# Own tiles for the last transposed columns and a chunk ring of four in a two-layer triangle kernel

**Trace summary.** The page is one execution under the profiler, slowest core; times in us unless marked ns, Lnnn a source line. Parts: engine busy times, 40 slices in busy tenths (PEclk is TensorE's granted clock), DMA queues, the critical chain, the costliest instruction groups (busy, mean ns, idle before and its releaser), DMA issues.

```text
span 953.1 us, 25571 instructions
## 1 busy us (share of the span) xinstructions
PE 808.2 (85%) x9308; PEld 774.6 (81%) x9308; DVE 730.7 (77%) x2122; ACT 633.0 (66%) x881; POOL 531.4 (56%) x428
## 2 busy tenths in 40 slices
PE   3765555778799999989999998999999999989776
PEld 2654455777698999879998998899989899989775
DVE  6899999696499949993779998519960898079796
ACT  4899998767377447753567776546753776257775
POOL 4558999575166407640774444306760667068776
PEclk9799999899899999999999999999999999999999
DMA  4236666559799439978666688848981797886686
GB/s 122 68 89 175 180 178 178 177 180 396 247 278 325 147 99 292 314 211 320 216 208 199 212 260 307 298 133 253 291 265 37 228 301 248 294 267 221 208 274 199
DMA packets 154451, 211.92 MB, mean 222 GB/s; under 512 B 10712, under 2 KB 92888, under 8 KB 152280
## 3 DMA queue, kind: packets, MB, share of 16 engines
q1 hardware_dynamic: 153464, 210.18, 69.5%
q10 hardware_dynamic: 864, 0.12, 0.1%
HBM read 126.37 MB, written 83.89 MB: 221 GB/s over the span
## 4 chain that ended last, share of the span: by engine, by line
PE 44%; DVE 22%; issue 11%; DMA 9%; ACT 7%; POOL 3%; SPq 3%; DVEq 0%; POOLq 0%; ACTq 0%
PE bank L1364 18%; PE ps_w L1404 7%; DVE stats L1096 7%; DMA xin<-in_x_dram 4%; PE bank L1344 4%; PE ps_t L1386 4%; PE bank L1345 4%; DVE xc L1184 2%; PE ps_x L1415 2%; DVE rhs L1063 1%; DVE ps_t L1184 1%; DVE split L1191 1%; DMA xin<-x 1%; PE bank L1329 1%; DMA xt<-xt 1%
## 5 line engine op out<-in xcount | busy, mean ns | idle before, releaser
L773 POOL TENSOR_TENSOR rstd<-var,minus_half 128x8 f32<-128x8 f32 x112 | 191.1, 1706 | 273.9 <-DVE var L1157 273.9
L1364 PE MATMUL bank<-rhs,lhs 128*128 128x128 f32 x1536 | 223.4, 277 | 13.6 <-issue 6.5
L1364 PEld LDWEIGHTS bank<-rhs,lhs 128*128 128x128 f32 x1536 | 196.2, 193 | 15.7 <-issue 10.0
L790 POOL TENSOR_TENSOR xc<-xin,stats 128x504 f32<-128x504 f32 x128 | 139.1, 1087 | 52.4 <-DVE split L1191 46.7
L877 ACT ACTIVATE sig<-bank 128x512 f32<-128x512 f32 x192 | 114.6, 609 | 43.3 <-PE bank L1345 35.7
L1415 PE MATMUL ps_x<-ident_b,split 128*128 128x128 bf16 x1024 | 83.2, 227 | 60.9 <-DVE split L1191 35.9
L915 ACT ACTIVATE xt<-ps_x 128x1024 bf16<-128x1024 bf16 x96 | 98.1, 1022 | 41.6 <-PE ps_x L1415 39.8
L1404 PE MATMUL ps_w<-w_out,opair 128*128 128x128 f32 x832 | 115.0, 282 | 12.4 <-ACT opair L899 10.4
L1415 PEld LDWEIGHTS ps_x<-ident_b,split 128*128 128x128 bf16 x1024 | 67.5, 102 | 71.1 <-DVE split L1191 40.8
L1096 DVE BATCH_NORM_STATS2 stats<-xin 128x6 f32<-128x128 f32 x512 | 119.0, 284 | 4.5 <-DMA xin<-in_x_dram 4.2
L1404 PEld LDWEIGHTS ps_w<-w_out,opair 128*128 128x128 f32 x832 | 106.2, 195 | 16.9 <-ACT opair L899 13.8
(11 more groups left out here) (154 smaller groups left out, 2190.0 us busy)
## 6 DMA issues: line engine op xcount, KB each, us to landing
chunk<-xt SPq DMA_DIRECT2D x80, 512.0 KB, 4.6
xin<-in_x_dram SPq DMA_DIRECT2D x128, 256.0 KB, 3.7
xt<-xt SPq DMA_DIRECT2D x64, 512.0 KB, 5.4
x<-xin SPq DMA_DIRECT2D x64, 256.0 KB, 4.7
xin<-x SPq DMA_DIRECT2D x64, 256.0 KB, 4.8
out_dram<-xin SPq DMA_DIRECT2D x64, 256.0 KB, 4.6
spill<-lhs SPq DMA_DIRECT2D x8, 1024.0 KB, 7.6
chunk<-xcol SPq DMA_DIRECT2D x16, 512.0 KB, 4.5
```

The costliest lines, as they stand in the source:

```text
L773: g.tensor_tensor(rstd[:, m % 2], var[:, m % 2], minus_half[:, :], ALU.pow).then_inc(rooted, 1)
L790: g.tensor_tensor(xc[:, h, :, lo:], src[:, :, lo:], stats[:, m % 4, :, 1:2].broadcast_to([P, COLS, C - lo]), ALU.subtract).then_inc(centre ...
L1364: last = mm(bank[:, n], operand_of(q // 4, "lhs", kh)[:, c, :], operand["rhs"][:, kh, c, :], start=kh == 0, stop=kh == HALVES - 1)
```

**Starting point.**

- time, median of 3 runs: 949.88 us (949.59 to 954.75)
- span of the profiled execution: 953.1 us
- TensorE (PE) busy: 808.2 us, 85%
- VectorE (DVE) busy: 730.7 us, 77%
- ScalarE (ACT) busy: 633.0 us, 66%
- GpSimd (POOL) busy: 531.4 us, 56%
- chain that ended last: PE 44%, DVE 22%, issue 11%, DMA 9%, ACT 7%, POOL 3%, SyncE's queue 3%
- chunk loads from `xt`, each 512 KB: 4.6 us from issue to landing (median)
- chunk loads from `xcol`, each 512 KB: 4.5 us
- `xt` stores, each 512 KB: 5.4 us
- x loads in layer 0, each 256 KB: 3.7 us
- HBM traffic: 126.37 MB read, 83.89 MB written

**Reference program.**

```python
# layer 0
z_norm = layer_norm(x, ln_w, ln_b)
a = (z_norm @ W_ap + b_ap) * sigmoid(z_norm @ W_ag + b_ag) * mask
b = (z_norm @ W_bp + b_bp) * sigmoid(z_norm @ W_bg + b_bg) * mask
x = x + (einsum('bikc,bkjc->bijc', a, b) @ W_z + b_z)
# layer 1
n = layer_norm(x, ln1_w, ln1_b)
left  = sigmoid(n @ left1)  * (n @ left2)
right = sigmoid(n @ right1) * (n @ right2)
p = layer_norm(einsum('nsre,nkre->nske', left, right), ln2_w, ln2_b)
out = x + (p @ out_w) * sigmoid(n @ gate)
```

**Modification.** The constructor of the program asks for 2,048 bytes of scratch for GpSimd's dynamic DMA instead of leaving the default. In the memory of each partition the chunk ring has four buffers instead of two. The columns of the last eight z steps rotate through four tiles instead of three: `opair` and three of a new tensor `staged`; `sig` is no longer used for them, and the waits that protected `sig` go. Chunk n is loaded once chunk n-4 has been projected (before: n-2). The first two chunks still wait for the columns staged in their buffers; the next two, whose buffers were never used before, are loaded as soon as their source is stored.

```diff
+CHUNK_RING = 4
+STAGED = 4
...
 def ring_before(n):
-    return n - 2
+    return n - CHUNK_RING
 def ring_uses(n):
-    return (n - DIRECT) // 2 + 1
+    return (n - DIRECT) // CHUNK_RING + 1
...
 def load_tick(n):
     if n < DIRECT + 2:
         return max(stored, TICK_OF[("store", "step", Z_LATE - 1)])
+    if n < DIRECT + CHUNK_RING:
+        return stored
     free = TICK_OF[("project", 2 * LAST_OF[ring_before(n)] + 1)]
     return max(stored, free)
...
-        chunk = sb("chunk", [P, 2, P * GRP], BF16)
+        chunk = sb("chunk", [P, CHUNK_RING, P * GRP], BF16)
+        staged = sb("staged", [P, STAGED - 1, P * COLS], BF16)
...
-        cols_staged += [sig[:, n].rearrange("p c t -> p (c t)").bitcast(BF16) for n in (1, 0)]
-        SIG_STAGED = Z_LATE
+        cols_staged += [staged[:, n] for n in range(STAGED - 1)]
+        OWN_STAGED = Z_LATE
...
-            return cols_staged[(m - SIG_STAGED) % 3]
+            return cols_staged[(m - OWN_STAGED) % STAGED]
...
             def load_chunk(n):
-                dst, landed = chunk[:, n % 2], chunk_landed[n % 2]
+                dst, landed = chunk[:, n % CHUNK_RING], chunk_landed[n % CHUNK_RING]
                 if n < DIRECT + 2:
...
-                else:
+                elif n >= DIRECT + CHUNK_RING:
                     sp.wait_ge(projected, after(2 * LAST_OF[ring_before(n)] + 1))
...
             def gates(h):
-                if h in (64, 65):
-                    act.wait_ge(col_stored[1 + 2 * s], 16 * STEPS // 2)
...
             def turn_out(m):
                 if o == 0:
-                    act.wait_ge(col_stored[2], 16 * STEPS // 2)
+                    act.wait_ge(col_stored[OWN_STAGED % 4], 16 * STEPS // 2)
...
             def col_out(m):
-                if m >= SIG_STAGED:
-                    if m % 3 != SIG_STAGED % 3:
-                        act.wait_ge(made, after(2 * NEEDS[0] - 1))
-                    if m - 3 >= SIG_STAGED:
-                        act.wait_ge(col_stored[(m - 3) % 4], 16 * ((m - 3 - 2 * STEPS) // 4 + 1))
+                if m >= OWN_STAGED:
+                    if m - STAGED >= OWN_STAGED:
+                        act.wait_ge(col_stored[m % 4], 16 * ((m - STAGED - 2 * STEPS) // 4 + 1))
...
-    nc = _bacc.Bacc("TRN2", target_bir_lowering=False, num_devices=1)
+    nc = _bacc.Bacc("TRN2", target_bir_lowering=False, num_devices=1, dynamic_dma_scratch_size=2048)
```

More of the change, by code:

```diff
@@ L410, in triangle_layers @@
         x_stored = [sem(f"x_stored{n}") for n in range(RING)]
-        chunk_landed = [sem(f"chunk_landed{n}") for n in range(2)]
+        chunk_landed = [sem(f"chunk_landed{n}") for n in range(CHUNK_RING)]
         gchunk_landed = [sem(f"gchunk_landed{n}") for n in range(2)]
@@ L484, in col_buffer @@
         def col_buffer(m):
-            if m < SIG_STAGED:
+            if m < OWN_STAGED:
                 return chunk[:, (m // 2) % 2, P * COLS * (m % 2):P * COLS * (m % 2 + 1)]
-            return cols_staged[(m - SIG_STAGED) % 3]
+            return cols_staged[(m - OWN_STAGED) % STAGED]
         sets = [
@@ L1318, in project @@
                     n = LOAD_OF[k]
-                    pe.wait_ge(chunk_landed[n % 2], 16 * ring_uses(n))
-                    buf = chunk[:, n % 2]
+                    pe.wait_ge(chunk_landed[n % CHUNK_RING], 16 * ring_uses(n))
+                    buf = chunk[:, n % CHUNK_RING]
                 pe.wait_ge(made, after(h - 2))
```

**Effect.** Change in run time: -0.38%.

The kernel after takes 948.79 us (median of 20 runs, 943.18 to 955.57); the kernel before, run beside it, 952.13 us (median of 20 runs, 949.32 to 960.35). The ratio is 0.9962, with a 95% interval of 0.9944 to 0.998: faster by 0.38%, or about 3.6 us. The prediction had 5.9 us, and gave the case of less than 0.5% a chance of 0.33.

A forecast was written before the change was run, and what follows sets the result against it. The prediction took the handover from first contraction to x steps as bound by a buffer wait, not arithmetic. Sum: 949.9 - 6.5 (wait) - 1.5 (ring) + 1 (early loads) + 1 (full queues) = 943.9 us; prediction 944.0, range 939.0 to 950.5.

The forecast's parts named there:

- the case of less than 0.5%: Whole kernel: time stays within 0.5% of the kernel before; chance 0.33, against 0.58 for faster and 0.09 for slower.
- the two early chunk loads: Chunks 34 and 35, middle of the first stage: SyncE waits about 5.4 us for a store; 1 us let through.
- the sigmoid's wait for the column's store: First contraction to x steps: sigmoid of half 64 stands 7.2 us, TensorE 6.5 us; removal worth at most 6.5 us.
- the ring: Chunk ring of four: takes TensorE's waits for landing chunks, 1.9 + 0.5 us, of which 1.5 us are counted.
- full queues: At the handover: DMA engines are full, TensorE's next data comes no sooner, so 1 us of the gain is lost.
- the way to a slower kernel: Several handovers: up to four chunk loads together delay x loads, 2 us at four; with SyncE's wait, about 955 us.
- The reserve for GpSimd: GpSimd's DMA scratch: not used by the queue of the chunks, so given nothing.
- The gain of the handover: Behind the handover TensorE is busy 49.65 of 53 us, so time won there should stay won.

**Why the prediction was wrong.**

The measured outcome is 0.38% faster (948.79 against 952.13 us, ratio 0.9962, 0.9944 to 0.998), where 0.62% was forecast. Of the 4.8 us between the 944.0 us forecast and the 948.79 us measured, 2.2 us are the base: the sum started from 949.9 us, the median of three runs, and 20 runs of the same kernel gave 952.13 us. The main cause of the gain is that two waits of nearly equal length at the handover from the first contraction to the x steps, 6.5 and 6.6 us, were removed together, worth 8.6 and 8.5 us in the two traces of the kernel. The main cause of the shortfall is that SyncE's new wait and the 1 MB of loads behind it held back an x load, worth 4.2 and 3.6 us in the two traces, where the prediction had let 1 us through.

**The step that failed: what the two early chunk loads cost was mis-sized.** The prediction saw that the two loads are issued right behind the last store of their source, and that SyncE must wait about 5.4 us for that store to land. It then let only 1 us through, since x loads are issued two ticks ahead. It had no term for the 1 MB that goes ahead of the next x load. In the trace SyncE issued nothing from 119.5 to 123.1 us, then the two chunks of 512 KB ahead of the x load, which took 6.76 us where it took 3.0 us in the kernel before, and VectorE stood 4.07 us for it. The stage has no slack to take that up: from 90 to 118 us VectorE, ScalarE and GpSimd are each busy for 27.14 to 27.65 of the 28 us. With the two loads moved six ticks later and nothing else changed, SyncE doesn't wait, this step is 0.0 us, a smaller loss of 1.1 us appears behind the moved loads, and the kernel took 946.1 us (ratio 0.9958, 0.9932 to 0.9984; not clear of the kernel after by the times). Two ticks of lead nearly covered the transfer alone, and did not cover the wait and the transfer together.

**The handover: the right place, half of the mechanism, and the size too small.** The prediction took the sigmoid's wait for the column's store as the one limit, put 6.5 us on its removal, counted the ring separately with 1.5 us, and let 1 us be lost to full queues. In fact TensorE had a second limit of nearly the same length in parallel with the first: the chunk after next, loaded into a ring of two behind the queue's other work. With the tiles alone (and the small reserve) TensorE stood 6.6 us for that chunk and the kernel did not become faster (952.09 us, ratio 1.0027). With the ring alone it stood 6.2 us behind the sigmoid and was slower (958.16 us, ratio 1.0088). Either half alone moves the handover by 0.4 us, as much as the reserve alone does; both together gain 8.6 us. Adding a term for each was wrong: they are not a sum but the longer of two. The rows from which the prediction priced the ring, 1.9 and 0.5 us of TensorE waiting for chunks, could not show this, since the wait was hidden behind the other one. And the price of standing was more than the 6.5 us: TensorE resumed at a granted clock of 0.50 and did 21 matmuls in 3 us where it does 40 at 1.00, which costs some 2 us more (an estimate from these rows) and which the prediction left out. Net of the 1 us it had taken off, the prediction had 7.0 us for both, 1.6 us too little. No loss to full queues shows.

**A step that was not in the sum: the burst.** Four chunks ahead means that four loads come due in one tick of the third contraction, before an x load that then took 13.69 us, 1 us more than in the kernel before; 1.7 and 0.8 us were lost there in the two traces. The prediction named bursts only as the way to a slower kernel, with 8 us. They cost a fraction of that, at one place.

**What held.** The reserve for GpSimd is worth nothing by itself (953.34 us, ratio 1.0012, 0.9986 to 1.0038). The gain of the handover stays won, since TensorE is the limit behind it. Put together from the steps measured, -8.6, +3.6 to +4.2 and +0.8 to +1.7, the kernel should gain 2.7 to 4.1 us; it gained 3.6 us. The fit is better than the method: other stretches of single traces differ by up to 4 us with no change in the kernel to explain it. That 948.79 us lies in the range forecast is in part luck, since the handover's gain was put too low and the losses too low as well.

**What stays open.** The ring alone is slower by some 8.4 us, and the steps in its trace account for 4.3. Single traces differ by up to 5 us before 60 us of the span, in step with the granted clock and not with the edit, so differences in the timed runs of under 0.3% between the variants are not settled; the attribution goes by the traces' steps. No run has SyncE's wait without the 1 MB behind it, so what the wait costs by itself is not known.

The experiments also point to a faster kernel. If the first two chunks go to the two buffers that were never used, so that SyncE waits for no landing, and the burst of four loads is spread over time, the kernel took 940.05 us in one group of six runs and 943.58 us in another of nine (ratios 0.9876 and 0.9906, the latter with an interval of 0.987 to 0.9941).

**What to carry to other kernels.**

A wait that ends last can hide another of the same length. Before a removed wait is priced, look at when everything else that the waiting engine needs is ready, and take the longer, not the sum of the rows; a row of 1.9 us for a chunk does not say that the chunk was early. Where TensorE stands for some microseconds, look at its granted clock behind the wait too: here it added some 2 us to 6.5. A load moved earlier in an in-order queue brings its own waits with it: put it some ticks behind the store that it needs, or into buffers that need no wait, and price the wait and the transfer against the lead of the loads behind it. When a ring gets deeper, list the loads by tick, and spread those that come due together.

**What the runs showed of the hardware.**

The granted clock before 60 us of the span differs between executions of one kernel: 0.67 and 0.95 from 28 to 60 us, 32 us in which TensorE completes 221 or 258 matmuls. Between these two traces it moves everything behind it by 4 us, more than the whole change. Read at one early event, ScalarE's 17th copy out of the transpose tile (45.8 us in the kernel before), twelve traces of ten kernels order themselves by that clock and not by the edit: at 0.95 they lie 0.5 and 0.8 us ahead of the kernel before, at 0.84 up to 1.9 us behind, at 0.67 to 0.74 from 1.4 to 4.1 us behind. For a change of a few us, the distance between two landmarks in the trace (-8.0 to -8.6 us over the handover in eight traces of six kernels with both halves of the change, -0.4 us with either half alone and with neither) is far sharper than the time of the whole kernel.

In all four traces in which TensorE stood for 5.8 to 6.6 us at the handover, the granted clock had fallen to 0.50 when it resumed; in the eight traces without that stand it was 1.00 there.
